# A graph network of four layers on one core: a third output buffer and GpSimd's queue for the end rows, a deeper edge stage, and lookups that start earlier

## The edit

The row pass gets three output buffers where it had two, and the stores of the gathered end rows are issued by GpSimd after the next gather, not by SP among its loads and stores. The first 20 lookups move into the softmax of layer 0, the next 144 into the sum of layer 0, and 36 stay in the edge MLP, two in each turn. In the sum GpSimd no longer adds the bias: TensorE adds `x` itself and the bias, as two products, to the accumulation. The edge MLP runs as a pipeline of one more step, with six buffers for source rows, eight accumulators (two for each of four uses) where it had four, and no copy of `z`: the square and the scaling read the accumulator. In the diff a line of "..." stands for lines left out; of the edge MLP mainly the new code is shown.

```diff
@@ -37,8 +37,9 @@
 UNITS = D // HEADS
 TABLE_W = 1024
 NO_NODE = 1 << 17
-FOUND_EARLY = 100
+FOUND_SOFT, FOUND_SUM, FOUND_TURN = 20, 144, 2
 SRC_BUFS = 6
+OUT_BUFS = 3
 FIRST, LAST, DEGREE = 0, 1, 2
 
 EPS = 1e-5
...
             return ctx.enter_context(k.nc.sbuf_tensor(f"{tag}_{name}", shape, F32))
         self.x2 = sb("x2", [D, 2, UT, D])
-        self.x, self.u, self.t, self.x1, self.out = (sb(n, [P, 2, UT, D]) for n in ("x", "u", "t", "x1", "out"))
+        self.x, self.u, self.t, self.x1 = (sb(n, [P, 2, UT, D]) for n in ("x", "u", "t", "x1"))
+        self.out = sb("out", [P, OUT_BUFS, UT, D])
         self.square = sb("square", [P, 2, UT, D])
         self.stats = sb("stats", [P, 2, UT, 6])
...
             sp.wait_ge(s["out_ready"], 3 * (u + 1))
-            sp.dma_start(self.rows_of(k.s[3], k.out, u), self.out[0:self.height(u), u % 2]).then_inc(s["stored_out"][u % 2], 16)
+            sp.dma_start(self.rows_of(k.s[3], k.out, u), self.out[0:self.height(u), u % OUT_BUFS]).then_inc(s["stored_out"][u % OUT_BUFS], 16)
 
     def store_first(self, sp, u):
         if self.has(u) and self.is_source(u):
...
             dve.wait_ge(s[f"full{n}_ready"], u + 1)
-            if u > 1 and n == 0:
-                dve.wait_ge(s["stored_out"][b], 16 * (u // 2))
+            if u >= OUT_BUFS and n == 0:
+                dve.wait_ge(s["stored_out"][u % OUT_BUFS], 16 * (u // OUT_BUFS))
             gain = m["gain"][0:P, b, lo:hi].unsqueeze(2).to_broadcast([P, hi - lo, D])
-            dve.tensor_tensor(self.out[0:P, b, lo:hi], self.bank(u, n)[:, :, 0:D], gain, ALU.mult).then_inc(s["out_ready"], 1)
+            dve.tensor_tensor(self.out[0:P, u % OUT_BUFS, lo:hi], self.bank(u, n)[:, :, 0:D], gain, ALU.mult).then_inc(s["out_ready"], 1)
 
 
 def row_pass(k):
 
 
...
         @block.sync
         def _(sp):
-            def store_ends(g):
-                if 0 <= g < 2 * per_end:
-                    sp.wait_ge(s["gathered"][g % 2], gathers_before(g))
-                    to, done = (k.s[0], s["stored_s0"]) if g < per_end else (k.d[0], s["stored_d0"])
-                    sp.dma_start(chunk(to, g % per_end), ends[:, g % 2]).then_inc(done[g % 2], 16)
             sp.dma_start(k.src_ix[:], k.args["src_cols"]).then_inc(s["index"], 16)
             sp.dma_start(k.dst_ix[:], k.args["dst_gather"]).then_inc(s["index"], 16)
             for u in turns_of:
                 rows.store_first(sp, u + 1)
                 rows.load(sp, u + 5)
                 rows.store(sp, u - 2)
-                store_ends(u + 1)
                 rows.store_second(sp, u - 1)
             for b in (0, 1):
-                sp.wait_ge(s["stored_out"][b], 16 * ((rows.units + 1 - b) // 2))
                 sp.wait_ge(s["stored_x1"][b], 16 * ((rows.sources + 1 - b) // 2))
                 sp.wait_ge(s["stored_x2"][b], 16 * ((rows.sources + 1 - b) // 2))
                 sp.wait_ge(s["stored_s0"][b], 16 * per_end // 2)
                 sp.wait_ge(s["stored_d0"][b], 16 * per_end // 2)
+            for b in range(OUT_BUFS):
+                sp.wait_ge(s["stored_out"][b], 16 * ((rows.units + OUT_BUFS - 1 - b) // OUT_BUFS))
 
         @block.gpsimd
         def _(pool):
+            def store_ends(g):
+                if 0 <= g < 2 * per_end:
+                    pool.wait_ge(s["gathered"][g % 2], gathers_before(g))
+                    to, done = (k.s[0], s["stored_s0"]) if g < per_end else (k.d[0], s["stored_d0"])
+                    pool.dma_start(chunk(to, g % per_end), ends[:, g % 2]).then_inc(done[g % 2], 16)
+
             def gather(g):
                 if not 0 <= g < 2 * per_end:
                     return
...
             for u in turns_of:
                 gather(u)
+                store_ends(u - 1)
 
         @block.vector
...
         block = ctx.enter_context(nc.Block())
+
+        @block.gpsimd
+        def _(pool):
+            for n in range(FOUND_SOFT):
+                find_places(pool, k, n).then_inc(s["found"], 16)
+            pool.wait_ge(s["found"], 16 * FOUND_SOFT)
 
         @block.vector
         def _(dve):
...
@@ -1207,7 +1217,7 @@
 
     nc, c = k.nc, k.c
     pairs = k.pairs
-    single = ["start", "found", "weighted_ready", "rowsT_ready", "sum_ready", "biased_ready", "agg_ready", "t_ready", "stats_ready",
+    single = ["start", "found", "weighted_ready", "rowsT_ready", "sum_ready", "agg_ready", "t_ready", "stats_ready",
               "joined", "squared", "variance", "root", "inverse", "masked", "shift_ready", "x1_ready"]
     with stage(nc, "b0", single, ["loaded_s", "loaded_x", "stored"], BUFS) as s, ExitStack() as ctx:
         def sb(name, shape, dt=F32):
@@ -1216,7 +1226,7 @@
         def bank(name):
             return [ctx.enter_context(nc.psum_tensor(f"b0_{name}{b}", [D, CH], F32)) for b in (0, 1)]
 
-        src, weighted, x, biased, t_, x1 = (sb(n, [D, BUFS, T, D]) for n in ("src", "weighted", "x", "biased", "t", "x1"))
+        src, weighted, x, t_, x1 = (sb(n, [D, BUFS, T, D]) for n in ("src", "weighted", "x", "t", "x1"))
         agg = sb("agg", [D, BUFS, CH])
         stats = sb("stats", [D, BUFS, T, 6])
         small = {n: sb(n, [D, BUFS, T]) for n in ("diff", "sum", "both", "square", "var", "sd", "r", "shift")}
@@ -1291,19 +1301,9 @@
 
         @block.gpsimd
         def _(pool):
-            places = iter(range(FOUND_EARLY))
-
-            def turn(loading, gathering, front, back, older):
-                for b in (0, 1):
-                    if front:
-                        j = front.buf(b)
-                        pool.wait_ge(s["loaded_x"][j], 16 * uses(front))
-                        wait_count(pool, s["agg_ready"], front.before().at(b))
-                        pool.tensor_tensor(biased[:, j], x[:, j], c["b_p"][:].unsqueeze(1).to_broadcast([D, T, D]), ALU.add).then_inc(s["biased_ready"], 1)
-                for n in islice(places, FOUND_EARLY // pairs):
-                    find_places(pool, k, n).then_inc(s["found"], 16)
-            unrolled_turns(pairs, turn)
-            pool.wait_ge(s["found"], 16 * FOUND_EARLY)
+            for n in range(FOUND_SOFT, FOUND_SOFT + FOUND_SUM):
+                find_places(pool, k, n).then_inc(s["found"], 16)
+            pool.wait_ge(s["found"], 16 * FOUND_SUM)
 
         @block.tensor
         def _(pe):
@@ -1320,8 +1320,9 @@
                     if back:
                         j = back.buf(b)
                         wait_count(pe, s["t_ready"], back.n(b) - 1)
-                        pe.wait_ge(s["biased_ready"], back.at(b))
-                        pe.matmul(psA[b][:], c["identity"][:], flat(biased, j), start=True, stop=False, skip_group_check=True)
+                        pe.wait_ge(s["loaded_x"][j], 16 * uses(back))
+                        pe.matmul(psA[b][:], c["identity"][:], flat(x, j), start=True, stop=False, skip_group_check=True)
+                        pe.matmul(psA[b][:], c["ones"][0:1, :], c["b_p"][0:1, :].unsqueeze(1).to_broadcast([1, T, D]), start=False, stop=False, skip_group_check=True)
                         pe.wait_ge(s["sum_ready"], back.at(b))
                         for t in range(T):
                             at = slice(t * D, (t + 1) * D)
@@ -1355,6 +1356,7 @@
                     if back:
                         j = back.buf(b)
                         dve.wait_ge(s["agg_ready"], back.at(b))
+                        dve.wait_ge(s["loaded_x"][j], 16 * uses(back))
                         wait_count(dve, s["x1_ready"], back.before().at(b))
                         dve.scalar_tensor_tensor(flat(t_, j), psA[b][:], 0.0, flat(x, j), ALU.max, ALU.add).then_inc(s["t_ready"], 1)
                 for b in (0, 1):
@@ -1389,140 +1391,171 @@
 
     nc, c = k.nc, k.c
     pairs = k.pairs
...
+    single = ["start", "found", "weight", "bounded", "degree_root", "out_norm", "both_norms", "dstT_ready", "srcT_ready", "srcT_kept", "dstheld_ready", "biased_ready",
+              "message_ready", "relu_ready", "sum_ready", "rst_ready", "hidden_ready", "hT_ready", "z_ready", "square_ready", "size_ready", "root_ready",
+              "inverse_ready", "x2_ready"]
+    with stage(nc, "l1", single, ["loaded_s", "loaded_d", "gathered", "stored"], SRC_BUFS) as s, ExitStack() as ctx:
         def sb(name, shape, dt=F32):
             return ctx.enter_context(nc.sbuf_tensor(f"l1_{name}", shape, dt))
 
         def bank(name):
             return [ctx.enter_context(nc.psum_tensor(f"l1_{name}{b}", [D, CH], F32)) for b in (0, 1)]
...
-        z, square = sb("z", [D, 2, T, D]), sb("square", [D, 2, T, D])
...
+        src = sb("src", [D, SRC_BUFS, T, D])
+        dst, x2 = (sb(n, [D, BUFS, T, D]) for n in ("dst", "x2"))
+        dstheld, neigh, srcT, biased = (sb(n, [D, BUFS, CH]) for n in ("dstheld", "neigh", "srcT", "biased"))
+        message, rst, hT = (sb(n, [D, 2, CH]) for n in ("message", "rst", "hT"))
+        square = sb("square", [D, 2, T, D])
         size, sd, r = (sb(n, [D, 2, T]) for n in ("size", "sd", "r"))
```

(230 more changed lines are left out.)

75 lines of the change are left out of this document (2 added, 73 removed).

## The computation

```python
x = _layernorm(x + _L0_gnn_ref(x, edge_index, ...))    # attention: relu(segment_sum(alpha * v[src]) @ Wp.T + bp + h)
x = _layernorm(x + _L1_gnn_ref(x, edge_index, ...))    # edge MLP:
#   m = relu(concatenate([h_src, h_dst]) @ W_edge + b_edge); neigh = segment_sum(m, dst)
#   out = relu(((1 + eps) * h + neigh) @ W1 + b1) @ W2 + b2
x = _layernorm(x + _L2_gnn_ref(x, edge_weight, ...))   # two degree-normalised graph convolutions
x = _layernorm(x + _L3_gnn_ref(x, edge_index_t, ...))  # attention with 8 heads, elu
```

## Baseline

| | |
|---|---|
| time before, median of three runs | 3620.49 us (3616.8 to 3627.56) |
| the profiled execution | 3623.26 us, span 3621.5 us |
| busy: TensorE, VectorE, ScalarE, GpSimd | 2864.0, 2332.1, 1854.4, 1723.7 us |
| TensorE's weight loads | 2015.1 us |
| DMA traffic | 512.90 MB, mean 142 GB/s |

### Its profile

The page is one execution under the profiler, slowest core; times in us unless marked ns, Lnnn a source line. Parts: engine busy times, 40 slices in busy tenths (PEclk is TensorE's granted clock), DMA queues, the critical chain, the costliest instruction groups (busy, mean ns, idle before and its releaser), DMA issues. The chain is left out here.

```text
span 3621.5 us, 51612 instructions
## 1 busy us (share of the span) xinstructions
PE 2864.0 (79%) x13792; PEld 2015.1 (56%) x13793; DVE 2332.1 (64%) x6646; ACT 1854.4 (51%) x6285; POOL 1723.7 (48%) x1658
## 2 busy tenths in 40 slices
PE   4999999999999888847745578688868869963894
PEld 3766666767666555525433345454545559952552
DVE  5877777777788699978933455433367720047884
ACT  4888888888888600007732344322235533311875
POOL 2444444444400000008867765377677747730776
PEclk9999999999999899978978888856555557665555
DMA  3444454444567544427732233255466646522441
GB/s 104 165 165 163 163 162 160 167 162 164 172 205 214 173 126 129 129 66 208 203 88 70 76 95 107 85 148 166 132 185 191 192 122 169 157 65 58 152 145 61
DMA packets 774958, 512.90 MB, mean 142 GB/s; under 512 B 53273, under 2 KB 732674, under 8 KB 774597
## 3 DMA queue, kind: packets, MB, share of 16 engines
q1 hardware_dynamic: 716294, 447.18, 40.1%
q0 software_dynamic: 51200, 49.58, 5.7%
q10 hardware_dynamic: 7200, 13.14, 1.1%
HBM read 355.40 MB, written 196.98 MB: 153 GB/s over the span
## 5 line engine op out<-in xcount | busy, mean ns | idle before, releaser
L862 PE MATMUL rows_psO<-row_out,rows_x1T 128*125 128x130 f32 (+1 forms) x2000 | 415.7, 292 | 27.2 <-DVE rows_out L987 26.5
L863 PE MATMUL rows_psO<-hidden_out,rows_hT 128*125 128x130 f32 (+1 forms) x2000 | 409.0, 288 | 0.0
L862 PEld LDWEIGHTS rows_psO<-row_out,rows_x1T 128*125 128x125 f32 (+1 forms) x2000 | 333.9, 203 | 101.2 <-issue 99.8
L1040 POOL DMA_INDIRECT rows_ends<-in_x,src_ix x200 | 214.8, 1074 | 297.2 <-DMA s<-rows_ends 216.9
L1040 POOL DMA_INDIRECT rows_ends<-in_x,dst_ix x200 | 211.4, 1057 | 264.5 <-DMA d<-rows_ends 204.7
L863 PEld LDWEIGHTS rows_psO<-hidden_out,rows_hT 128*125 128x125 f32 (+1 forms) x2000 | 323.8, 202 | 0.0
L1695 ACT ACTIVATE conv_weighted<-conv_src,edge_scale 128x128 f32<-128x128 f32 x400 | 127.6, 389 | 350.8 <-DMA conv_src<-d,found 205.8
L845 PE MATMUL rows_psT<-rows_x1T,hidden_in 128*128 128x500 f32 (+1 forms) x500 | 277.2, 637 | 26.8 <-ACT rows_x1T L839 26.3
L2197 POOL DMA_INDIRECT out<-b_out,out_ix x200 | 200.2, 1001 | 185.2 <-ACT b_out L2186 126.1
L874 ACT ACTIVATE rows_square<-rows_psO 125x128 f32<-125x128 f32 (+1 forms) x1000 | 260.3, 279 | 53.9 <-PE rows_psO L863 53.6
L1718 PEld LDWEIGHTS conv_psA<-c_L_gnn_W,conv_agg 128*128 128x128 f32 x800 | 171.2, 316 | 183.7 <-DVE conv_agg L1783 112.3
(11 more groups left out here) (352 smaller groups left out, 7263.3 us busy)
## 6 DMA issues: line engine op xcount, KB each, us to landing
rows_x<-in_x SPq DMA_DIRECT2D x100, 500.0 KB
out<-rows_out SPq DMA_DIRECT2D x100, 500.0 KB
s<-rows_x SPq DMA_DIRECT2D x50, 512.0 KB, 3.9
b_x<-d SPq DMA_DIRECT2D x100, 256.0 KB
conv_src<-s SPq DMA_DIRECT2D x100, 256.0 KB, 3.1
h_dst<-in_dst_ext ACTq DMA_DIRECT2D x50, 256.5 KB
s<-rows_ends SPq DMA_DIRECT2D x50, 256.0 KB, 8.6
d<-rows_ends SPq DMA_DIRECT2D x50, 256.0 KB, 8.5
```

The source lines that it names most:

```text
L862: pe.matmul(self.tile(u, t), self.x1T[:, b, h, at:at + P], self.k.row_out[:], start=(t == lo), stop=False, skip_group_check=True)
L863: last = pe.matmul(self.tile(u, t), self.hT[:, b, h, at:at + P], self.k.hidden_out[:], start=False, stop=(t == hi - 1), skip_group_check=True)
L1040: pool.indirect_dma_start(out=ends[:, b, t], out_offset=None, in_=k.args["x"], in_offset=bass.IndirectOffsetOnAxis(ap=ix[:, n * T + t:n * ...
```

## On the chip

New time over old: 0.9572, so faster.

The kernel takes 3461.88 us (median of 4 runs, 3460.28 to 3469.08), beside 3618.64 us for the kernel before; the ratio is 0.9572, with an interval of 0.9541 to 0.9603. The span of the profiled execution went from 3621.5 to 3461.3 us, 160.2 us less.

The account below looks back on a forecast made before the run. It took GpSimd's gathers and lookups, then the shared accumulators' loop, to bound the edge MLP, TensorE the row pass, VectorE the sum; 3620 - 120 - 15 + 3 = 3488 us, predicted as 3485, between 3430 and 3540.

Parts of the forecast that it names:

- 120 us less in the edge MLP: Edge MLP: 14 us for 25 pairs plus 25 us filling and draining, 375 us instead of about 495.
- 15 us less in the row pass: Row pass: VectorE waits 80.3 us for output stores, but pace-setting TensorE only 26.5 us; 15 us counted as gain.
- 3 us more in the sum of layer 0: Sum of layer 0: VectorE stays the bound, lookups just fit; 0 to 5 us counted lost, 3 in the total.
- the loop through shared accumulators: Edge MLP behind the lookups: a pair still takes 16.4 us with no engine full, TensorE busy 130 of 160 us.
- the 14 us for all 25 pairs: Edge MLP: each pair takes 14 us, from 13.6 us of GpSimd transfers for 18 pairs and TensorE's 13.4 us.
- its reading of a wait: Row pass: VectorE waits 80.3 us for output stores, TensorE 26.5 us for what follows; 15 us counted as gain.
- VectorE as the bound: Sum of layer 0: VectorE stays the limiting engine, with 160 of 180 us.
- TensorE's bias products: Sum of layer 0: 50 added products, 716 ns for each half, about 36 to 70 us; a 28.5 us wait goes.
- The 144 lookups: Sum of layer 0: lookups at 1.001 us plus 0.27 us of issue make 183 us, just within the stage.
- The 20 in the softmax: Softmax of layer 0: 20 lookups moved there hide, costing no time.
- The way to a slower kernel: Edge MLP keeps 16.4 us loop (60 us less), sum 60 us longer, row pass 20 slower: 3640 us; slower, chance 0.02.

## Afterwards

### Why the prediction was right in its total and wrong on the row pass

The forecast was 3485 us, made of 3620 us for the kernel before, 120 us less in the edge MLP, 15 us less in the row pass, and 3 us more in the sum of layer 0; measured were 3461.88 us.

**The edge MLP is the main cause: 136.6 of 160.2 us.** The forecast said that GpSimd's lookups and gathers bound a pair first, at 1.36 us for each of 17, and the loop through shared accumulators behind that, at 16.4 us, and that ten transfers and a deeper pipeline bring 14 us a pair. After the change the stage took 375.7 us where it had taken 512.3, measured from the last product of the sum to its own last, with 14.0 us a pair while lookups last and 12.0 to 12.6 us behind them. Both halves were needed. With the old pipeline and the early lookups the stage took 433.9 us, at 16.7 us a pair. With the new pipeline and the late lookups it took 460.8 us, at 23.9 us a pair until the lookups ended and 11.9 us after that. So the lookups' move alone is worth 78.4 us, the pipeline alone 51.5, and both 136.6. The parts of the new pipeline were not tried one by one. The forecast counted the stage from a later mark: from its first gather to its last product it took 495.6 us before and 361.3 us after, where the forecast had 375. So the term was 14 to 17 us too small. The step that missed is the 14 us for all 25 pairs: about eight pairs came behind the lookups, and at 12.0 to 12.6 us each they make some 14 us of it, by an estimate from these rates.

**The row pass: the step that failed is its reading of a wait.** The forecast took VectorE's 80.3 us of waiting for stores of the output as a lack of output buffers, and the 26.5 us of TensorE behind it as what a third buffer could give, of which it counted 15. The pass ended 23.3 us earlier in the profile of the changed kernel, and 16.1 and 13.5 us earlier in two kernels that share its row pass; that this is close to 15 is luck, since it came by other means. With two output buffers in place of three the kernel took 3467.89 us, 6 us more than with three and within the spread of the runs, and VectorE's wait for those stores still fell from 80.3 to 37.0 us, and TensorE's behind it from 26.5 to 4.4. With three output buffers and the end rows stored by SP's queue, TensorE still waited 25.3 us for VectorE's output. What made the units faster is that the end rows come more slowly. Stored by GpSimd's own queue, behind the gathers, and with two buffers, a chunk (512 gathered rows) takes 12.9 us where it took 9.6, since GpSimd stands still 6.4 us on average for each store to land; VectorE then waits 16.1 us for loads of the input and no longer for stores, and a node unit (1,000 nodes) takes 9.02 us instead of 9.51. When the end rows got a third buffer and came every 6.7 us, a unit took 10.16 us while they came and 8.97 us afterwards, and the kernel took 3516.07 us. When they were paced to one a unit, stored by GpSimd, the kernel took 3482.91 us, beside 3480.49 us with SP's stores. The 8.97 us are nearly what the changed kernel's units take, so at 12.9 us a chunk the end rows cost the units next to nothing. Set against 8.97 us a unit, the same hundred chunks cost the units some 76 us at 6.7 us a chunk, 54 us at 9.6 and 5 us at 12.9, which are estimates from these unit times.

The Trainium skill's page Trainium Kernel Development and Optimization (Key Constraints) says that transfers issued from the queues of SyncE (SP), ScalarE and GpSimd run on the same 16 DMA engines and interleave, and that another issuing engine only saves issue time. The traces agree: with a chunk of end rows every 9.05 us from GpSimd's queue a unit takes 9.42 us, and with one every 9.55 us from SP's queue 9.44 us.

**The pass gave half of that back, or more.** The units ended 46 us earlier, but the slow chain of end rows now ends last: its last store goes out at 1231.0 us, SP waits 23.0 us for it, and the pass ends only 23.3 us earlier. In the two other kernels with this row pass SP waits 35.1 and 31.0 us. The forecast had no term for this.

**TensorE's clock in the row pass moved with the gaps.** Between 450 and 650 us TensorE was busy 189 of 200 us before, 196 us after, and 186 us with the end rows at their densest, and the granted clock was 0.94, 0.97 and 0.91; it is a mean of the two levels, 1.2 and 2.4 GHz.

**The sum of layer 0 and the softmax: about right, by steps that were not.** The forecast kept VectorE as the bound and counted up to 5 us lost to TensorE's bias products, 36 to 70 us of added work. Ninety halves of such products kept TensorE busy for 50.4 us, so the 100 are about 56 us. TensorE is now the full engine, with 159.2 of 160 us, and VectorE has 145.1. Even so the sum, from its first load to its last product, took 189.7 us where it had taken 194.9. Over 180 us of it TensorE's busy time rose from 133.9 to 177.1 us, so idle time took in most of the added work, and the granted clock rose from 0.90 to 0.98; that the clock made up for the rest is argued, as no run changed the clock alone. The 144 lookups at 1.004 us and 0.30 us between two fitted in, as the forecast said. The 20 in the softmax did not hide: from the graph stage's last product to the sum's first load it was 51.1 us before and 55.3 us after. The softmax's last vector instruction ends just as GpSimd issues the last of these lookups, and the sum's first load goes out 5.0 us after it, where it was 0.8 us; that the lookups are the cause is read from this order, as no run left them out. Together the two stages took 245.0 us, where it was 246.0.

**The way to a slower kernel did not come.** The forecast's rival of 3640 us had the edge MLP keep its old loop at 16.4 us a pair, the sum 60 us longer, and the units of the row pass slowed by 20 us of end-row transfers. The new pipeline left that loop behind, and the sum did not grow. Crowding by end rows is real, as the 3516.07 us with a third end-row buffer show, but the change thinned the end rows.

What stays open: which part of the new edge pipeline gave how much was not tested. Why the loads of the input land late at a mean DMA share (busy time of the 16 DMA engines) of 0.46 to 0.54 and not at 0.43 was not tested either, nor was a rate between 9.6 and 12.9 us a chunk, at which the units might keep their pace and the chain end with them.

### What to carry to other kernels

A wait for a store's landing says that a buffer was held, not that another buffer cures it: where the same traffic delays all transfers, the wait moves to the next one (with a third output buffer alone in the row pass, 80.3 us for output stores became 89.2 us for input loads). Background transfers with a whole stage to run in can cost less at a slow rate than at a fast one; a wait of their queue can be a useful brake, and taking it away with a third end-row buffer cost 54 us here. That the slowest rate that still ends with the stage is the best is likely, but no run tried it. Where two limits lie closely behind each other, as GpSimd's issue and the accumulators' loop did (about 23 and 16.4 us a pair), lift both: alone they gave 78.4 and 51.5 us, together 136.6.

### What the runs showed of the hardware

A plain store of 256 KB issued by GpSimd kept it busy for 0.80 us, less than one gather of 128 rows (1.00 us, and 0.30 us to the next), but it landed only after 6.3 us (median), behind four gathers of the same queue. That the gathers delayed it is not shown: stores of the same size from SP's queue, among the units' loads and stores, took 8.6 us in the kernel before. Unexpected was how early traffic was felt: units of the row pass took 9.0 us at a DMA share of 0.43, 9.4 us at about 0.47 and 10.2 us at 0.51 to 0.54, and 9.0 us again, in the same kernel, at 0.36 when the end rows were done.
